# One core, attention and a routed feed-forward layer: every engine's step list laid in a second order

### What is the reference?

```python
# x: (8, 512, 128). _L0_attn_ref: one head of width 128, rotary, causal softmax.
x = x + _layernorm(_L0_attn_ref(_layernorm(x), wq, wk, wv, wo))
x = x + _layernorm(_L0_ffn_ref(_layernorm(x), g1, g2, w_down, ..., w1, w2, w3))

def _forward(x, ...):                       # inside _L0_ffn_ref
    h = _rmsnorm(x, g1)
    c = h @ w_down                          # 128 -> 64
    q, k, v = rope(split(c @ wq)), rope(split(c @ wk)), split(c @ wv)   # 16 heads of 4
    attn = softmax(where(causal, q @ k.T / 2, -inf))
    x = x + (attn @ v) @ w_up
    res, t = x, _rmsnorm(x, g2)
    probs = softmax(t @ router_w)           # 8 experts
    vals, idx = top_k(probs, 2)
    y = sum over the two experts of gate * ((silu(t @ w1[e]) * (t @ w3[e])) @ w2[e])
    return res + y
```

### What does the change do?

Only the lists in ORDER change: the same steps, each once, in another order on TensorE, ScalarE, VectorE and GpSimd. FILL_ORDER, the step bodies, the expert stage and the end are as before. Because banks are dealt by position in TensorE's list, steps can also get another bank. GpSimd's sends (f_send0 to f_send7) go four before and four behind the power a_rrstd, where they went six and two.

```diff
--- before.py
+++ after.py
@@ -63,28 +63,28 @@
 
 ORDER = {
     "PE": """
-        m_x1_0 f_pv2 m_shift0 m_x1_1 m_x1_2 m_e00 m_e01 f_o1 m_x1_3 m_e02 m_x1_4 m_e03 m_x1_5 f_pv3 a_xT
-        m_x1_6 m_e04 m_x1_7 a_qkv0 m_x1_8 m_x1_9 a_qkv1 a_qkv2 m_x1_10 a_qkv3 m_x2_0 p_hT m_x2_1 m_shift1
-        m_x2_2 p_cT f_o2 m_e10 m_x2_3 p_qkv0 f_o3 m_e11 m_x2_4 p_qkv1 m_e12 m_x2_5 f_oT m_x2_6 m_e13 m_x2_7
-        m_x2_8 f_up m_pv0 m_x2_9 m_x2_10 a_qT m_x3_0 m_e14 m_shift2 m_x3_1 a_kT m_e20 m_x3_2 m_e21 a_s0 a_s1
-        m_x3_3 m_e22 a_s2 m_x3_4 a_s3 m_x3_5 f_tT m_e23 m_x3_6 p_k0 m_x3_7 p_k1 f_logits a_p0 a_p1 m_e24
-        m_x3_8 m_pv1 m_o0 m_x3_9 p_q0 m_x3_10 p_q1 m_shift3 a_p2 f_rank m_e30 p_x0 p_x1 a_oT p_x2 p_x3 m_e31
-        p_x4 a_r p_x5 p_x6 m_e32 p_x7 m_e33 p_x8 p_x9 m_e34 p_x10""",
+        m_x1_0 f_pv2 m_x1_1 m_shift0 m_x1_2 f_o1 m_e00 m_x1_3 m_e01 a_xT m_x1_4 m_e02 a_qkv0 m_x1_5 m_e03
+        m_x1_6 m_e04 m_x1_7 m_x1_8 a_qkv1 a_qkv2 m_x1_9 a_qkv3 m_x1_10 p_hT m_x2_0 m_x2_1 f_pv3 m_x2_2
+        m_x2_3 p_cT f_o2 m_x2_4 m_x2_5 m_shift1 p_qkv0 m_x2_6 m_x2_7 p_qkv1 m_e10 m_x2_8 m_x2_9 m_e11 f_o3
+        m_e12 a_qT m_x2_10 f_oT a_kT m_e13 m_x3_0 f_up m_pv0 m_x3_1 m_shift2 m_e14 a_s0 m_x3_2 a_s1 m_x3_3
+        a_s2 m_e20 m_x3_4 m_x3_5 p_k0 m_x3_6 p_k1 m_x3_7 m_e21 f_tT a_s3 m_x3_8 f_logits m_e22 p_q0 m_e23
+        m_x3_9 p_q1 m_x3_10 m_pv1 m_o0 m_e24 m_shift3 p_x0 a_p0 p_x1 a_p1 a_p2 m_e30 f_rank p_x2 a_oT p_x3
+        p_x4 m_e31 a_r p_x5 p_x6 m_e32 p_x7 m_e33 p_x8 p_x9 m_e34 p_x10""",
     "ACT": """
-        f_pv2 m_e00 m_e01 m_e02 m_e03 f_pv3 a_xT a_qkv0 a_qkv1 p_keep a_qkv2 a_qkv3 p_hT m_e04 p_cT m_e10
-        p_qkv0 m_e11 p_qkv1 f_oT f_sq m_e12 m_pv0 m_e13 a_qT m_e14 m_e20 a_s0 a_s1 m_e21 a_s2 p_slot0 a_s3
-        f_tT p_slot1 m_e22 m_e23 p_slot2 a_p0 m_pv1 p_q0 f_exp p_q1 a_p2 m_e24 a_oT m_e30 m_e31 m_e32 m_e33
-        m_e34""",
+        f_pv2 m_e00 a_xT m_e01 m_e02 a_qkv0 a_qkv1 a_qkv2 a_qkv3 p_hT m_e03 m_e04 p_keep f_pv3 p_cT p_qkv0
+        p_qkv1 m_e10 m_e11 a_qT f_oT m_e12 p_slot0 f_sq m_e13 m_pv0 a_s0 m_e14 a_s1 a_s2 p_slot1 m_e20
+        p_slot2 f_tT m_e21 a_s3 p_q0 m_e22 m_e23 p_q1 f_exp m_pv1 a_p0 m_e24 a_p2 m_e30 a_oT m_e31 m_e32
+        m_e33 m_e34""",
     "DVE": """
-        m_cut0 m_x1_0 p_rnorm m_shift0 m_x1_1 a_stats m_x1_2 m_x1_3 m_x1_4 p_stats a_norm m_x1_5 f_o1 p_norm
-        m_x1_6 m_x1_7 p_ms m_x1_8 a_rope m_x1_9 m_x1_10 m_cut1 m_x2_0 m_shift1 m_x2_1 f_o2 m_x2_2 f_o3
-        m_x2_3 m_x2_4 m_x2_5 m_x2_6 m_x2_7 f_up m_x2_8 m_x2_9 m_x2_10 m_cut2 m_x3_0 f_ms m_shift2 a_kT
-        m_x3_1 p_rope p_cut m_x3_2 a_s0 a_s1 m_x3_3 a_s2 m_x3_4 a_s3 m_x3_5 p_k0 p_k1 m_x3_6 f_logits m_x3_7
-        f_route0 f_route1 m_x3_8 a_p1 f_route2 f_route3 m_o0 m_x3_9 m_x3_10 m_cut3 m_shift3 f_at f_rank p_x0
-        p_x1 p_x2 p_x3 p_x4 f_count p_x5 p_x6 p_x7 a_r p_x8 p_x9 a_rstat p_x10""",
+        m_x1_0 p_rnorm m_cut0 a_stats m_x1_1 m_shift0 m_x1_2 a_norm m_x1_3 f_o1 m_x1_4 p_stats m_x1_5 m_x1_6
+        m_x1_7 m_x1_8 p_norm m_x1_9 m_x1_10 p_ms m_x2_0 m_x2_1 m_cut1 m_x2_2 m_x2_3 f_o2 a_rope m_x2_4
+        m_x2_5 m_shift1 m_x2_6 m_x2_7 m_x2_8 f_o3 m_x2_9 m_x2_10 a_kT m_cut2 m_x3_0 f_up p_rope p_cut f_ms
+        m_x3_1 m_shift2 a_s0 m_x3_2 a_s1 m_x3_3 a_s2 m_x3_4 m_x3_5 p_k0 p_k1 m_x3_6 m_x3_7 a_s3 m_x3_8
+        f_logits f_route0 f_route1 m_x3_9 f_route2 f_route3 m_x3_10 f_at m_cut3 m_o0 m_shift3 p_x0 a_p1 p_x1
+        f_rank p_x2 p_x3 p_x4 f_count a_r p_x5 a_rstat p_x6 p_x7 p_x8 p_x9 p_x10""",
     "POOL": """
-        p_x1 a_rstd p_rstd p_rs a_ropeq a_ropek p_rope p_cut f_rs f_t0 p_slots f_t1 f_send0 f_send1 f_send2
-        f_send3 f_send4 f_send5 a_rrstd f_send6 f_send7""",
+        p_x1 a_rstd p_rstd a_ropeq p_rs a_ropek p_rope p_cut p_slots f_rs f_t0 f_t1 f_send0 f_send1 f_send2
+        f_send3 a_rrstd f_send4 f_send5 f_send6 f_send7""",
     "SP": """
         p_rows""",
 }
```

### What does the profiler show before the change?

How to read it: one execution, slowest core, us unless ns; L and a number is a source line. 1 busy time by engine, 2 the same in 40 slices (tenths; PEclk the granted TensorE clock), 3 DMA queues, 4 the chain that set the end, 5 groups by cost and what they waited for, 6 DMA issues and landing times.

```text
span 773.2 us, 15313 instructions
## 1 busy us (share of the span) xinstructions
PE 621.2 (80%) x4680; PEld 380.4 (49%) x4681; DVE 504.0 (65%) x1616; ACT 394.8 (51%) x791; POOL 365.7 (47%) x406
## 2 busy tenths in 40 slices
PE   2546779999999999989999998989861799989900
PEld 1223445656656656655655663555531456656600
DVE  5445476696896887887788788686715344444456
ACT  1203337656656655756746754754540455555515
POOL 4226028029157357555635823631154254554565
PEclk9757979999999999999999999999985799999955
DMA  6100100100100100100010010010044322222163
GB/s 185 37 0 0 28 1 1 28 2 1 28 30 1 28 30 1 28 29 1 5 45 9 1 42 17 2 45 11 2 124 130 73 77 68 75 75 69 45 241 95
DMA packets 37995, 33.10 MB, mean 43 GB/s; under 512 B 6384, under 2 KB 33072, under 8 KB 37920
## 3 DMA queue, kind: packets, MB, share of 16 engines
q1 hardware_dynamic: 33616, 23.39, 11.4%
q0 software_dynamic: 4320, 8.92, 3.5%
HBM read 17.09 MB, written 12.01 MB: 38 GB/s over the span
## 4 chain that ended last, share of the span: by engine, by line
PE 56%; DVE 22%; issue 8%; POOL 8%; ACT 4%; DMA 1%; DVEq 0%; SPq 0%; ACTq 0%; POOLq 0%
PE wide L855 8%; DVE nmax L1140 7%; PE wide L660 6%; PE small L640 5%; PE small L685 5%; PE small L871 4%; PE small L672 4%; PE small L698 3%; PE small L727 3%; PE wide L665 2%; PE small L862 2%; DVE a_st L1121 2%; PE small L644 2%; DVE a_xn L1132 2%; PE small L712 2%
## 5 line engine op out<-in xcount | busy, mean ns | idle before, releaser
L1140 DVE TENSOR_REDUCE nmax<-small 128x1 f32<-128x512 f32 (+3 forms) x352 | 216.6, 637 | 52.4 <-PE small L644 49.1
L954 ACT ACTIVATE pT<-wide 128x1024 f32<-128x1024 f32 x160 | 159.3, 1022 | 58.8 <-PE wide L665 57.6
L640 PE MATMUL small<-kz,qT 128*128 128x256 bf16 (+3 forms) x512 | 124.3, 304 | 7.8 <-DVE nmax L1140 7.2
L1069 POOL DMA_INDIRECT token_rows<-m_row,place_u x64 | 63.1, 986 | 123.2 <-DVE place_u L1346 85.4
L660 PE MATMUL wide<-qT,kz 128*128 128x512 bf16 (+3 forms) x512 | 99.0, 307 | 8.7 <-DVE qT L1287 8.5
L1087 POOL DMA_INDIRECT result_rows<-pT,dest x71 | 68.2, 960 | 69.3 <-issue 36.9
L644 PE MATMUL small<-future_sb,idb 128*128 128x128 bf16 (+2 forms) x352 | 86.1, 245 | 0.0
L685 PE MATMUL small<-pT,v_pad 128*5 128x512 f32 (+3 forms) x1024 | 75.2, 433 | 1.7 <-issue 1.4
L1401 DVE TENSOR_TENSOR pT<-pT,wide 128x256 f32<-128x256 f32 x71 | 29.9, 421 | 70.5 <-ACT pT L989 70.5
L855 PE MATMUL wide<-kz,pT 128*128 x142 | 75.1, 611 | 0.1
L660 PEld LDWEIGHTS wide<-qT,kz 128*128 128x128 bf16 x512 | 44.3, 100 | 43.2 <-issue 11.2
(11 more groups left out here) (199 smaller groups left out, 1235.7 us busy)
## 6 DMA issues: line engine op xcount, KB each, us to landing
pT<-token_rows SPq DMA_DIRECT2D x71, 65.0 KB, 1.8
kz<-k_all SPq DMA_DIRECT2D x32, 128.0 KB, 2.4
kz<-result_rows SPq DMA_DIRECT2D x16, 256.0 KB, 5.0
x<-L_attn_x SPq DMA_DIRECT2D x8, 256.0 KB, 3.6
kz<-L_ffn_w SPq DMA_DIRECT2D x2, 1024.0 KB, 8.1
out<-x SPq DMA_DIRECT2D x8, 256.0 KB, 2.2
result_rows<-pT,dest POOLq DMA_INDIRECT x71, 2.2
token_rows<-m_row,place_u POOLq DMA_INDIRECT x64
```

Of the source, the lines that this page charges most:

```text
L640: pe.matmul(bank[:, at:at + keys], qT1[:, m.parity, g, tile * P:(tile + 1) * P], kz[:, m.parity, g, r, 0:keys], start=(r == r0), stop=Fals ...
L954: act.activation(pT[:, g % 2, s, :], wide[:, w % 2, :], ACT.Exp, scale=SCALE_B)\
L1069: pool.indirect_dma_start(token_rows[:, :], bass.IndirectOffsetOnAxis(ap=place_u[:, n, t:t + 1], axis=0), m_row[:, n, t, :], None).then_in ...
L1140: ins = dve.tensor_reduce(nmax[:, tile, g * R + r0:g * R + r0 + heads], bank[:, 0:heads * (tile + 1) * P].rearrange("p (h k) -> p h k", h= ...
```

### How long did it take before?

| quantity | value |
|---|---|
| median of 3 runs | 774.64 us (772.87 to 774.85) |
| the profiled execution's own time | 775.13 us |
| its span | 773.2 us |
| mean granted TensorE clock | 0.92 |
| busy: TensorE, its weight loads | 621.2 us (80%), 380.4 us (49%) |
| busy: VectorE, ScalarE, GpSimd | 504.0 us (65%), 394.8 us (51%), 365.7 us (47%) |
| chain that ended last | TensorE 56%, VectorE 22%, issue 8%, GpSimd 8%, ScalarE 4% |
| VectorE waiting at most for | nmax, on TensorE's mask matmul: 49.1 us, 63 times |
| GpSimd waiting at most for | token_rows, on place_u: 85.4 us, 6 times |

### What was predicted before the run?

TensorE was taken as nearly the whole bound in steady batches. Gains of 8 times 1.3, some 10 us, less about 4 us for new hand-overs, led to 768 us, with 757 to 780 as the range.

### What happened to the run time?

Run time went up by 0.78%.

The changed kernel takes 780.73 us (median of 21 runs) where the kernel before takes 774.28 us (21 runs beside them). The ratio is 1.0078, with a 95% interval of 1.0055 to 1.0100: slower by 6.4 us, under one per cent but clear of the noise. The profiled execution took 779.96 us with a span of 778.1 us. Three of the 21 runs took 772.0 to 772.6 us, at a mean granted clock of 0.924 to 0.927 where the other 18 show 0.912 to 0.916; the median stands for the latter.

The account below looks back on a forecast made before the run.

Parts of the forecast that it names:

- The power between the sends is worth nothing: GpSimd's a_rrstd among the sends: no gain, as VectorE's a_xn starts 0.84 us after the power ended, behind its own maximum.
- m_x1_2 and f_o1 fill the 0.98 us before m_e00: TensorE between m_shift0 and m_e00: the two steps placed there should fill the 0.98 us wait on the qT copy.
- ahead of p_stats on VectorE: VectorE's list: the new order brings a_norm before p_stats, part of the expected 1.3 us off each batch.
- 1.3 us off each batch: TensorE gaps in steady batches, pmf and mf turns and first full apm turn: 8 times 1.3, some 10 us gained.
- nearly the whole bound: Steady batches: TensorE matmuls cover 58.47 of 61.76 us; VectorE, ScalarE and GpSimd have room.
- The late p_qkv and f_up: Later p_cT, p_qkv, f_up delay GpSimd's chain; TensorE waits about 1.5 us more per batch, giving 786 us; slower has chance 0.25.

### Why was the prediction wrong?

**The main cause.** Most of the slowdown comes from the order of GpSimd's list: four sends ahead of the power a_rrstd (the inverse root for the attention output's normalisation) and four behind it, instead of six and two. With the six and two put back into the changed kernel and nothing else, the time falls from 780.73 to 776.61 us, which is 4.1 of the 6.4 us; what is left is 1.0026 times the kernel before, with an interval that reaches 0.9999. Put alone into the kernel before, the four and four split costs 6.1 us (780.85 against 774.8 us, ratio 1.0086, interval 1.0054 to 1.0117). That this is close to the 6.4 us of the whole change does not make it the same loss: the two arise in different ways. The four full turns measured (each from VectorE's reciprocal of a_r to the next one), in one profiled execution of each:

| us | kernel before | the split alone | changed kernel | changed, six and two |
|---|---|---|---|---|
| GpSimd's addition x<-x,a_xn starts behind its input | 0.40 to 1.16 | 2.91 to 3.68 | 0.38 to 1.04 | 0.21 to 0.46 |
| a_ve on VectorE at the turn's head | 0.17 to 0.27 | 0.17 | 0.24 to 0.90 | 0.17 to 0.32 |
| matmuls wait before m_e00 | 0.80 to 0.99 | 0.80 to 0.99 | 1.22 to 2.04 | 1.35 to 1.45 |
| matmuls wait before the transposes of a_xn | none | 0.52 to 1.25 | none | none |
| the four turns | 61.92, 61.32, 61.71, 61.29 | 62.38, 62.34, 62.39, 62.33 | 63.74, 61.96, 62.04, 63.38 | 62.17, 61.39, 61.80, 61.35 |

With the split alone, the path is GpSimd's own list. The first thing in its next turn is the addition, a send takes some 1.3 us of it from start to start, and in every turn the addition comes 2.5 us later, which is two sends. TensorE then waits before the transposes of a_xn. In the changed kernel the addition is no later behind its input than before, because VectorE's a_r and a_rstat (the attention output and its statistics) moved forward in the same change: the power starts 5.6 us before the addition's input is ready (340.96 and 346.52), where the kernel before has 3.0 us (343.30 and 346.30). With these two steps put back late and the four sends left behind the power, the addition was 3.1 to 3.8 us late and the kernel took 792.35 us. What the split still costs in the changed kernel is smaller: the addition is up to 0.6 us later than it would be with six and two, it falls on VectorE's a_ve and stretches it, and the wait before m_e00 grows to 2.04 us. In the two turns without a fall of the clock the wait is 0.60 and 0.25 us longer than with six and two, and the turn 0.57 and 0.24 us. The rest is the granted clock, below.

**"The power between the sends is worth nothing": wrong, and worth 4.1 us.** The prediction looked at the power's one consumer. VectorE indeed has the power 0.84 us before it needs it. But the two sends behind the power were called awaited by nobody near; they are awaited by GpSimd's own next step, through its list. Two sends more had to be priced against that step: 2 times 1.3 us, with 0.4 to 1.2 us of delay there already, and against the earlier a_r, which takes most of that off again. Of the 12.7 us between the forecast of 768 us and the measured 780.7, this step is 4.1; the other 8.6 are the gain of the next steps, which did not come.

**"m_x1_2 and f_o1 fill the 0.98 us before m_e00" (two TensorE jobs laid ahead of the first exponentials' product): wrong.** The gap grew to between 1.2 and 2.0 us, and with the split undone it was still 1.2 to 1.45 us. The prediction read TensorE's list and did not lay VectorE's beside it: there m_cut0 moved behind the normalisation of a_r, and a_stats (0.86 + 0.38 + 0.17 us at the least) and a maximum now stand ahead of the copy of m_shift0 that m_e00 waits for. What TensorE got to do in the meantime was less than what VectorE had to.

**a_norm "ahead of p_stats on VectorE": a cost was missing.** a_ve writes four elements a row and takes 0.17 us, but 0.45, 0.89 and 0.90 us in three turns in which GpSimd's addition was running; it ended each time with the addition (348.43 against 348.39). With six and two sends in the changed order it took 0.17 to 0.32 us. The page "SBUF — State Buffer" of the Trainium skill says in its section "Who interferes with whom" that VectorE's tensor_scalar in a two-port mode and GpSimd exclude each other, the later one waiting until the first is done, and that tensor_reduce never contends: the ends in this trace agree, and so do the maxima at 299.10 and 299.70, which took their usual 0.68 and 0.67 us beside GpSimd's rotation. Overlap with GpSimd also accounts for VectorE's 10 us of added busy time: the three small steps of p_ms took 0.15, 0.16 and 0.17 us in the kernel before and 0.81, 0.67 and 0.66 us in the changed one, where GpSimd's rotation of q runs beside them; 1.7 us in a turn, over six turns. They took as long in the changed order with six and two sends, so they are no part of the 4.1 us.

**"1.3 us off each batch": nothing came of it.** The prediction counted four gaps of TensorE, 0.98, 0.50, 0.48 and 0.36 us, in a stretch where its matmuls leave 1.50 us open; they add to 2.32. The last three are idle times of weight loads. The matmuls behind them, in the kernel before:

```profile
341.21 0.40 PE L640 MATMUL small<-kz,qT 128*128 128x128 bf16 x4 [0.22 <-DVE nmax L1140]
...
341.97 0.39 PE L640 MATMUL small<-kz,qT 128*128 128x512 bf16 x1
...
352.89 0.66 PE L672 MATMUL small<-idf,a_xn 128*128 128x128 f32 x4
```

They wait 0.22 us, 0.15 us (the matmul ahead ends at 341.82) and 0.06 us (352.83). So beside the 0.98 us there was only 0.4 us to gain in this stretch, and 1.3 us asked for nearly all of both. With the split undone, the four full turns measured average 61.68 us against 61.56 of the kernel before. TensorE's waits between 123 and 480 us only changed places. Before:

```profile
PE wide L660 <- DVE qT L1287: 6.3, 10, 1.0
PE small L778 <- DVE q_rows L1283: 5.4, 12, 0.7
PE small L640 <- DVE nmax L1140: 2.4, 8, 0.6
```

The changed order with six and two sends:

```profile
PE small L640 <- DVE nmax L1140: 8.4, 17, 1.0
PE wide L660 <- DVE qT L1287: 6.7, 5, 1.4
...
PE small L778 <- DVE q_rows L1283: 0.8, 2, 0.6
```

Together 14.1 and 15.9 us. The wait on the cut maxima went, that on freed maxima came; it seems because the statistics of a_r now stand between two maxima. The gaps were read as slots that TensorE's list could fill, while they come from a row of VectorE and GpSimd steps around the turn's end that has little slack of its own. Two runs bear on that. With VectorE's m_cut0 and its copy of m_shift0 put back ahead of a_stats, the wait on that copy fell from 8.1 to 1.2 us, but 10.3 us came up before the transposes of a_xn and the kernel took 785.15 us. With 0.8 us of VectorE work left out of each turn (and six and two sends), it took 773.60 us, 3.0 us less. TensorE being "nearly the whole bound" was true as an average over the turn, and not there.

**The granted clock: a term, never in the sum.** In two of the changed kernel's full turns the clock fell from 1.00. It is 0.52 from 223.80 to 227.30 us, that is 1.2 GHz nearly throughout, and 0.74 from 411.50 to 418.00; the first stands behind a gap of 1.22 us before m_e00 and other waits (TensorE busy for 1.38 of the 3 us before 224), the second behind one of 2.04 us (busy 0.96 of the 3 us before 412). With the split undone, in the kernel before and with the split alone in it, no full turn of the profiled run had such a fall. The page "TensorE: Matmul & The Clock Gate" of the Trainium skill puts the half rate down to how busy TensorE was shortly before, and both places agree. But a gap of 2.04 us before m_e00 at 287.46 was followed by no fall. In this execution the falls cost more than the waits themselves: of the 4.4 us by which the four turns are longer than with six and two (251.1 against 246.7 us), 3.6 lie in the two turns with a fall, whose matmuls took 59.58 and 59.48 us where the other two had 58.06 and 58.25. So by estimate some 2.8 us of the 4.4 are clock. That the longer waits bring the falls about fits these places, but is read from one execution of each kernel. How much of the changed kernel's 6.4 us is clock in the other runs isn't settled. The split alone in the kernel before needs no clock for its loss: its four turns had none of these falls and were 0.5 to 1.0 us longer each.

**What held, and what stays open.** The late p_qkv and f_up, the strongest way to a slower kernel in the prediction, did nothing: the wait of the k transposes for GpSimd's rows between 123 and 480 us is 0.5 us in total with the split undone. 768 us and the range from 757 to 780 both missed, the median by 0.7 us at the upper end. Of the 6.4 us some 4 are undone by the split alone. The remaining 2 are the reordered rest, and the interval (0.9999 to 1.0054) leaves open whether they are real. If they are, the profiled runs place them behind the full turns. From the copy of m_shift3 in the last full turn to the expert stage's first matmul it takes 149.6 us in the kernel before, 151.2 in the changed kernel and 151.8 with the split undone. The first draining turn, in which the prediction expected 1.3 us of gain, has 1.1 and 1.4 us of these. The filling turns differ by some 4 us either way between profiled executions (the fourth a_r starts at 216.35 us in the kernel before, 212.26 in the changed one, 215.98 with the split undone), so the ends of single profiled runs are no measure of the change.

### What carries over to other kernels?

When steps of an in-order engine are moved around a step that others wait for, price what now stands behind it against the next step in that engine's own list, across the loop's edge too; here two sends of 1.3 us moved behind a power, and nothing else, lengthened four full turns by 0.8 us on average and the kernel by 6.1 us. Read a reordering on all engines at once: a gap on TensorE that a VectorE step ends is filled only if VectorE's row up to that step gets no longer, and where the row itself has no slack, shifting steps only moves the wait to the next hand-over. Read such gaps on the matmul rows: the weight load that was idle for 0.36 us stood in a gap of 0.06 us between matmuls. Tiny steps on a critical row should not be laid beside a long GpSimd instruction: here one of 0.17 us took up to 0.90.

### What did the runs show of the hardware?

VectorE instructions on 4 elements a row, 0.15 to 0.17 us alone, took 0.24 to 0.90 us where they overlapped a GpSimd tensor_tensor of 512 or 256 elements. The four a_ve steps at the head of a turn ended 0.04 us behind the addition each time. Three steps in a row were stretched, in the changed kernel's timeline:

```profile
296.50 1.27 POOL L515 TENSOR_TENSOR a_work<-a_qkv_sb,cos_a_sb 128x512 f32<-128x512 f32 x1 [3.35 <-ACT a_qkv_sb L888]
297.72 1.43 POOL L518 TENSOR_TENSOR a_work<-a_qkv_sb,sin_a_sb 128x256 f32<-128x256 f32 x2
...
296.98 0.81 DVE L1256 TENSOR_TENSOR p_m<-p_mv,p_rstd 128x4 f32<-128x4 f32 x1
297.82 0.67 DVE L1258 TENSOR_TENSOR p_m<-p_m,p_rstd 128x4 f32<-128x4 f32 x1
298.52 0.66 DVE L1260 TENSOR_SCALAR p_ms<-p_m 128x4 f32<-128x4 f32 x1
```

The first ended with GpSimd's product L515 (297.79 against 297.77), the third with the pair L518 (299.18 against 299.15), and the second, at 298.49, half-way through that pair; so it seems that a chain of small steps moves at GpSimd's pace, one of its instructions at a time. Maxima read from PSUM kept their 0.55 to 0.69 us beside the same GpSimd work.
